# Attention with its sequences written out, and a step's features turned behind the second turning of probabilities

### What does this kernel compute?

```python
qs, ks = softmax(q), softmax(k)              # features of the linear attention
gl = log_sigmoid(k) / 16                     # its gate
sq, sk = rotary(q), rotary(k)
def step(S, inp):                            # S: one 128 x 128 state per head
    q_t, k_t, v_t, g_t = inp
    S = S * exp(g_t)[..., None] + k_t[..., None] * v_t[..., None, :]
    return S, einsum('bhk,bhkv->bhv', q_t, S)
_, o_gla = scan(step, S0, (qs, ks, v, gl))   # over the tokens
scores = einsum('bqhd,bkhd->bhqk', sq, sk) * 128 ** -0.5
attn = softmax(where(causal, scores, lowest))
y = einsum('bhqk,bkhd->bqhd', attn, v)
x = x + (0.5 * y + 0.5 * o_gla) @ Wo
```

### What does the change do?

The loop over sequences is written out. In a step, the features and queries of the tile before are turned after the second turning of probabilities and the last scores, not ahead of them. The first turned tile of the next sequence's input goes to the bank `tr_ps[0]` and waits for the local products (`local_ready`), not for the residual; the features wait for its copies in turn.

```diff
             def sequence(b, last):
                 for g in range(KV):
                     unit(KV * b + g, b, g, not (g == KV - 1 and last), not last)
-            if B > 1:
-                with eng.Fori(0, B - 1) as b:
-                    sequence(b, False)
-            sequence(B - 1, True)
+            for b in range(B):
+                sequence(b, b == B - 1)
...
                     if more and g == KV - 2:
-                        turned_x(b + 1, s, tr_ps[1])
+                        turned_x(b + 1, s, tr_ps[min(s, 1)])
...
                     if more and g == KV - 2:
-                        x_low(b + 1, s, tr_ps[1])
+                        x_low(b + 1, s, tr_ps[min(s, 1)])
...
             def turn_next_x(c, b, i):
 
                 if i == 0:
-                    pe.wait_ge(x2_added[0], NT // 2 * c)
+                    pe.wait_ge(local_ready, NT * (c + 1))
                 else:
                     pe.wait_ge(state_ready, (NT - 1) * (c + 1) + i)
                     pe.wait_ge(qr_t_ready, NT * (c + 1) + i)
-                turn_x(b, i, tr_ps[1])
+                turn_x(b, i, tr_ps[min(i, 1)])
...
-            def turn_features(a):
+            def turn_features(a, b, i, g, more):
+                if more and g == KV - 2 and i == 0:
+                    pe.wait_ge(x_t_ready, NT * (b + 1) + 1)
                 pe.wait_ge(rot_ready, a + 1)
...
             def turn_queries(a, ua, i, c, b, g, more):
-                if more and g == KV - 2:
+                if more and g == KV - 2 and i:
                     pe.wait_ge(x_t_ready, NT * (b + 1) + i + 1)
...
                     if c is not None:
                         turn_probs(c, s, 3)
                         scores(c, s, 1, g)
-                    if prepare and s:
-                        turn_features(NT * ua + s - 1)
-                        turn_queries(NT * ua + s - 1, ua, s - 1, c, b, g, more)
                     if c is not None:
                         turn_probs(c, s, 2)
                         scores(c, s, 0, g)
                         if held and s == 0:
                             project_held(c - 1, g - 1, (0,))
+                    if prepare and s:
+                        turn_features(NT * ua + s - 1, b, s - 1, g, more)
+                        turn_queries(NT * ua + s - 1, ua, s - 1, c, b, g, more)
                     if prepare and s:
                         products(NT * ua + s, ub, s, gn)
                         linear(NT * ua + s - 1, ua, s - 1, p)
...
                 if prepare:
-                    turn_features(NT * ua + NT - 1)
+                    turn_features(NT * ua + NT - 1, b, NT - 1, g, more)
                     turn_queries(NT * ua + NT - 1, ua, NT - 1, c, b, g, more)
```

### What does the profiler show before the change?

One profiled execution on the slowest core, in us unless ns is written; L12 is line 12 of the kernel. 1 busy time (PEld: TensorE's weight loads), 2 busy tenths in 40 slices (PEclk: granted clock), 3 DMA queues, 4 the chain that ended last, 5 costly groups with the idle time before them and its releaser, 6 DMA issues. The chain is left out here.

```text
span 3165.4 us, 55557 instructions
## 1 busy us (share of the span) xinstructions
PE 2748.6 (87%) x16184; PEld 1734.8 (55%) x16184; DVE 2003.0 (63%) x4823; ACT 1494.2 (47%) x4530; POOL 1310.6 (41%) x1381
## 2 busy tenths in 40 slices
PE   3899999989999999999999999999957877848783
PEld 2566566656656665666556566656533434326562
DVE  5666667666666666676676667666637667546662
ACT  4545455545545554554455555545522122126562
POOL 3434334433433443353344334433204444547773
PEclk9899999999999999999999999999969888879887
DMA  4000000000000000000000000000031221239885
GB/s 153 28 1 15 28 1 1 14 29 1 14 22 8 1 14 28 1 12 4 28 1 14 28 1 1 1 28 1 1 116 54 80 79 53 93 115 267 224 216 140
DMA packets 94704, 151.98 MB, mean 48 GB/s; under 512 B 11045, under 2 KB 45445, under 8 KB 93792
## 3 DMA queue, kind: packets, MB, share of 16 engines
q1 hardware_dynamic: 80016, 128.27, 12.1%
q0 software_dynamic: 14336, 16.19, 3.1%
q10 hardware_dynamic: 80, 4.19, 0.4%
HBM read 117.41 MB, written 44.54 MB: 51 GB/s over the span
## 5 line engine op out<-in xcount | busy, mean ns | idle before, releaser
L378 ACT ACTIVATE prob<-score_ps,neg_max 128x512 f32<-128x512 f32 (+3 forms) x512 | 271.1, 530 | 429.9 <-DVE neg_max L537 376.8
L734 PE MATMUL score_ps<-kr_t,qr_t 128*128 128x512 f32 (+3 forms) x1024 | 371.8, 455 | 31.4 <-issue 23.1
L292 POOL TENSOR_TENSOR decay<-keys 128x512 f32<-128x512 f32 x128 | 134.1, 1047 | 632.0 <-DVE keys L585 632.0
L269 POOL TENSOR_TENSOR parts<-qk,rope 128x640 f32<-128x640 f32 x128 | 197.2, 1541 | 453.2 <-ACT qk L399 425.5
L759 PE MATMUL out_ps<-prob_t,val 128*128 128x512 f32 (+3 forms) x1024 | 302.6, 438 | 13.6 <-ACT prob_t L384 12.0
L537 DVE TENSOR_REDUCE neg_max<-score_ps 128x1 f32<-128x512 f32 (+3 forms) x512 | 243.6, 485 | 57.6 <-PE score_ps L736 53.5
L545 DVE TENSOR_SCALAR prob<-prob,inv_sum 128x512 f32<-128x512 f32 (+3 forms) x512 | 247.4, 483 | 18.0
L759 PEld LDWEIGHTS out_ps<-prob_t,val 128*128 128x128 f32 x1024 | 184.6, 190 | 129.9 <-issue 83.2
L416 ACT ACTIVATE soft<-qk,neg_top 128x128 f32<-128x128 f32 x640 | 247.0, 387 | 8.1 <-DVE neg_top L559 7.8
L592 DVE TENSOR_TENSOR q_dec<-tr_ps,decay 128x512 f32<-128x512 f32 x128 | 88.2, 689 | 230.6 <-ACT decay L432 216.4
L801 PE MATMUL qkv_ps<-wq_high,x_t_high 128*128 128x512 f16 x512 | 198.2, 387 | 15.8 <-DVE wkv_low L485 15.8
(11 more groups left out here) (268 smaller groups left out, 7652.9 us busy)
## 6 DMA issues: line engine op xcount, KB each, us to landing
e_wg<-in_L_ffn_W_gate_dram SPq DMA_DIRECT2D x32, 512.0 KB
e_wu<-in_L_ffn_W_up_dram SPq DMA_DIRECT2D x32, 512.0 KB
e_wd<-in_L_ffn_W_down_dram SPq DMA_DIRECT2D x32, 512.0 KB
x_in<-_attn_hidden_states_dram SPq DMA_DIRECT2D x8, 1024.0 KB, 5.2
x_acc<-_attn_hidden_states_dram SPq DMA_DIRECT2D x8, 1024.0 KB, 5.3
x<-x_acc SPq DMA_DIRECT2D x8, 1024.0 KB, 5.5
r_xb<-x SPq DMA_DIRECT2D x8, 1024.0 KB
r_xr<-x SPq DMA_DIRECT2D x8, 1024.0 KB
```

What stands on the lines that cost most here:

```text
L269: nc.gpsimd.tensor_tensor(parts[:, 1, :].rearrange("p (h d) -> p h d", d=HALF), qk[:].rearrange("p (h d) -> p h d", d=HALF), rope[:, i, 1: ...
L292: nc.gpsimd.tensor_tensor(decay[:, 0:NSUB * P].rearrange("p (c s) -> p c s", s=P), mid.to_broadcast([P, NSUB, P]), run.unsqueeze(1).to_bro ...
L378: nc.scalar.activation(prob[:, i % 2, 0:w], score_ps[i % 2][:, 0:w], ACT.Exp, bias=neg_max[:, j:j + 1], accum_out=row_sum[:, j:j + 1]).the ...
L734: nc.tensor.matmul(score_ps[i % 2][:, 0:w], qr_t[p][:, h, i * P:(i + 1) * P], kr_t[p][:, 0:w], start=True, stop=False)
```

### How fast was the old version?

| | us |
|---|---|
| median of 3 runs | 3180.15 (3170.63 to 3181.63) |
| the profiled execution's own time | 3167.19 |
| its span in the profile | 3165.4 |
| TensorE (PE) busy | 2748.6 (87%) |
| VectorE (DVE) busy | 2003.0 (63%) |
| ScalarE (ACT) busy | 1494.2 (47%) |
| GpSimd (POOL) busy | 1310.6 (41%) |
| TensorE busy from 1000 to 1300 us, in the attention | 285.21 of 300.00 |
| TensorE busy from 1900 to 2200 us, mostly the last sequence | 288.20 of 300.00 |

### Did it help?

The edit cost 1.5% of the run time.

The kernel after takes 3223.7 us (median of 8 runs, 3222.36 to 3229.23) where the kernel before took 3175.71 us (8 runs beside it): a ratio of 1.0152, interval 1.0141 to 1.0163. It is about 48 us slower.

What follows compares the result with a forecast made beforehand. TensorE, busy about 95% of every stretch, bounds the attention. About 53 us lost over 96 steps, less 24 us for the loop and some 4 us for the residual's wait, gives about 25 us slower: 3205 us, range 3148 to 3240.

Steps and rivals of the forecast that it cites:

- the way to the other side: Attention step: VectorE's chain, not TensorE, sets its length; loop and residual gains stay whole, about 3145 us; chance of faster 0.27.
- The wait for the softened features: TensorE, before the features in a step: 0.31 us in the step shown, 24.8 us in all, would be filled.
- The new wait would add 0.76 us to a step: TensorE before the second turning, until VectorE's low-part read ends: 1.07 us idle instead of 0.31, 53 us over 96 steps.
- the 0.2 us taken off: Attention step, behind the new wait: about 0.2 us of the slip would be made up by shorter waits later.
- Up to 1.13 us in a step: Steps where VectorE does the next sequence's statistics or low parts first: TensorE's added wait reaches up to 1.13 us.
- The written-out sequences, 24 us: Loop over sequences: TensorE's stand of about 4 us before first scores goes, six turns back, about 24 us gained.
- The residual's wait, 9.3 us: Next sequence's first turned features: 9.3 us in six places goes, but the next wait follows; some 4 us counted.

### Why the prediction came out in its direction and range, and where its sizes missed

The kernel became 48 us slower because TensorE, in the new order, comes to the second turning of probabilities before VectorE has read the bank that it writes: it stands there for 154.3 us in 96 places, 1.6 us each on the mean. The order alone, put into the kernel before, made it 73 us slower (3252.1 against 3179.22 us); taking only the order back from the kernel after made it 93 us faster (3130.92 against 3223.7 us), and the wait fell to 1.9 us; moving VectorE's read earlier without touching TensorE's order made it 53 us faster (3170.96 us), and the wait fell to 55.5 us. Not all of the 154 us is new time: with the old order the waits ahead of the turned features took 66 us in 97 places, and 14.3 us in 4 places in the kernel after. That VectorE's chain sets the step, so that the new wait costs nothing, was the way to the other side that the prediction named; it is out.

- **The wait for the softened features would be filled.** Right: from 400 to 2300 us it took 24.8 us in 71 places before, and none after.
- **The new wait would add 0.76 us to a step (1.07 us where 0.31 us stood), 0.2 us of it made up by shorter waits later: 0.55 us in 96 steps, 53 us in all.** The mechanism, the place and the 0.76 us were right; the step that failed is the 0.2 us taken off, for which no row was given. With the order alone in the kernel before, 90 of the 93 steps that have the new order (the last unit prepares nothing, so they are not 96) grew by 0.755 us on the mean: nothing was made up. With the sequences written out as well, 82 of the 93 grew by 0.82 us, the wait being 1.32 to 1.56 us in units where VectorE has nothing else to do. VectorE's decayed queries waited longer too: 277.2 us from 400 to 2300 us, until TensorE had turned the softened features, where they had waited 186.5 us for the decays. The order cost 93 us beside the written-out sequences, 40 us more than forecast; the 0.2 us is about half of that, and the next point has most of the rest.
- **Up to 1.13 us in a step where VectorE takes the next sequence's statistics or low parts first.** There TensorE stood for 1.75 to 2.15 us, but most such steps grew by only 0.6 to 0.9 us, inside this bound. In 11 of the steps with statistics it was 2.4 to 2.6 us, because TensorE's granted clock fell behind the stand (0.62 and 0.52 in the 4 us behind one of them), a cost that the prediction didn't have. By the starts of the output's matmuls (L757), of the second and third such step of each of seven units 11 are 17.1 to 17.7 us long, and 3, without the fall, 15.4 to 16.0 us; the fallen clock costs some 1.66 us each, about 18 us in all.
- **The written-out sequences, 24 us.** Right in direction, about half in size: written out, they made the attention 44 us shorter (2146.3 against 2190.4 us between the first and last head's output). The six stands of about 4 us were read rightly, but behind each of them the granted clock was 0.50 for 2 us, and a whole turn cost 6.5 us, 39 us in six. The other 5 us are not explained piece by piece.
- **The residual's wait, 9.3 us, worth some 4 us because the same step meets the next wait.** Right: with the order as before, the other bank made the attention 4.0 us shorter (2142.2 against 2146.3 us), by one trace of each, too little to show in the kernel's time.

That the sum came as near as it did (3205 us against 3223.7 us) is luck: two terms were too small and have opposite signs, about 20 us too little gained by the loop and some 40 us too little lost by the order. The forecast loss was 25 us, the measured one 48 us.

The Trainium skill's "Runtime: NRT & Kernel Launch", section "Instruction fetch mechanics", says that a taken branch whose target is not in the loaded pages makes the engine wait for a fetch. The stands of 3.4 to 4.2 us at the loop's turn, which are gone without the loop, agree with it; no run here shows the fetch itself.

### What carries over to other kernels?

Before work is moved to fill a short wait, ask what that work was itself covering: here 1.1 us of turnings lay over the time in which another engine read the next instruction's bank, and filling 0.3 us laid 1.6 us bare. In a combined change, measure the parts: here a gain of 48 us (3179.22 to 3130.92 us without the new order) and a loss of 93 us showed as one loss of less than 50 us. Take nothing off a new wait for time made up later unless a row shows it: here the 0.2 us taken off was not made up. And a stand of the engine that sets the time is priced with what its clock does behind it, not by its own length alone.

### What did the runs show of the hardware that was not expected?

TensorE's granted clock fell to half, the lower of its two levels, behind single stands inside an otherwise full stretch. In the kernel before it was 1.00 until the loop's turn, TensorE stood for 3.97 us, and the clock was 0.66 and 0.50 until 1229 us; behind each of the six turns' stands (3.4 to 4.2 us) it was 0.50 for 2 us. In the kernel after, TensorE stood for 2.14 us in a unit with statistics, and the clock was 0.62 and 0.52 in the 4 us behind, with turnings of queries at 1.06 us instead of 0.60 us. With the sequences written out and the old order the same place (1197 to 1201 us) shows 1.00 throughout. The length of a stand did not decide it alone: in the kernel after the clock fell behind 11 of 14 stands of 1.91 and 2.14 us, and behind none of 14 stands of 1.93 and 2.00 us in other steps. What decided it is open.
